# Long cross attention: two ScalarE casts of the keys' upper part, and the subtractions behind them, at other key tiles

## The edit

For every batch b from 2 on, the cast and the subtraction of chunk 1 of batch b + 3 move from tiles 0 and 1 to tiles 2 and 3. For every b from 1 on, those of chunk 0 of batch b + 4 move from tiles 10 and 11 to tiles 9 and 10. Chunk 2 stays at tiles 4 and 5.

```diff
                 if b + 3 < B and b:
-                    for ch, kt in ((0, 0), (1, 3), (2, 5)) if b == 1 else ((1, 0), (2, 4)):
+                    for ch, kt in ((0, 0), (1, 3), (2, 5)) if b == 1 else ((1, 2), (2, 4)):
                         f[kt].append(("high", b + 3, ch))
                         f[kt + 1].append(("low", b + 3, ch))
                 if b + 4 < B:
                     if b:
-                        f[10].append(("high", b + 4, 0))
-                        f[11].append(("low", b + 4, 0))
+                        f[9].append(("high", b + 4, 0))
+                        f[10].append(("low", b + 4, 0))
                     for ch in range(3) if b else ():
                         f[6 + 2 * ch].append(("keys", b + 4, ch))
                         f[7 + 2 * ch].append(("blend", b + 4, ch))
```

## The computation

```
q = rope((x_query @ Wq.T).reshape(B, T_q, h, d).transpose(0, 2, 1, 3))   # h = 16, d = 8, T_q = 56
k = rope((x_kv @ Wk.T).reshape(B, T_k, h, d).transpose(0, 2, 1, 3))      # T_k = 1500
v = (x_kv @ Wv.T).reshape(B, T_k, h, d).transpose(0, 2, 1, 3)
attn = softmax(einsum('bhqd,bhkd->bhqk', q, k) * SCALE)
out = einsum('bhqk,bhkd->bhqd', attn, v)...reshape(B, T_q, DIM) @ Wo.T
```

## The kernel as it stood

| | |
|---|---|
| time, median of 3 runs | 1400.84 us (1395.42 to 1401.84) |
| profiled execution: its own time | 1395.82 us |
| profiled execution: span | 1394.0 us |
| busy over the span: PE, DVE, ACT, POOL | 91%, 76%, 58%, 60% |
| busy from 700 to 1220 us (520 us): PE, DVE, ACT, POOL | 505.23, 435.44, 403.25, 382.48 us |
| granted TensorE clock from 700 to 1220 us | 1.00 |
| waits of PE's weight loads for the exponential (L2204), 700 to 1220 us | 81.7 us in 146 waits |
| waits of "low" (L2264) for "high" (L2188) on GpSimd, 700 to 1220 us | 46.7 us in 25 waits |
| issue to landing of the transfers with key_parts | 2.4 to 8.9 us, median 4.5 |

### Profiler output for the unedited kernel

One profiled execution on the slowest core, in us unless ns is written; L12 is line 12 of the kernel. 1 busy time (PEld: TensorE's weight loads), 2 busy tenths in 40 slices (PEclk: granted clock), 3 DMA queues, 4 the chain that ended last, 5 costly groups with the idle time before them and its releaser, 6 DMA issues.

```text
span 1394.0 us, 41872 instructions
## 1 busy us (share of the span) xinstructions
PE 1266.3 (91%) x17134; PEld 888.4 (64%) x17134; DVE 1065.1 (76%) x1817; ACT 802.1 (58%) x1760; POOL 840.3 (60%) x839
## 2 busy tenths in 40 slices
PE   6887999999996998578999999999999999988998
PEld 4556787778983666245565666656656656565986
DVE  6795676766668887776878888888888887886556
ACT  2541435346662343156777777777778777777541
POOL 6675232262568566677677786776777867765033
PEclk9887999999997999889999999999999999999999
DMA  5000900014521404646865565465565555546112
GB/s 140 2 1 22 290 3 2 2 40 142 148 57 27 74 23 78 137 112 123 174 119 145 119 129 136 109 147 126 113 145 130 118 137 99 123 84 183 44 48 55
DMA packets 84847, 136.15 MB, mean 98 GB/s; under 512 B 19809, under 2 KB 68322, under 8 KB 81314
## 3 DMA queue, kind: packets, MB, share of 16 engines
q1 hardware_dynamic: 80946, 125.87, 38.6%
q0 software_dynamic: 3712, 7.61, 1.9%
HBM read 98.38 MB, written 40.76 MB: 100 GB/s over the span
## 4 chain that ended last, share of the span: by engine, by line
PE 43%; ACT 7%; DVE 3%; issue 3%; POOL 3%; DMA 2%; SPq 0%; POOLq 0%; ACTq 0%; DVEq 0%
PE ps L2032 9%; PE ps L2048 8%; PE ps L1994 6%; PE ps L1985 6%; PE ps L2008 4%; ACT ARENA L2204 3%; ACT ARENA L2188 2%; PE ps L2510 2%; PE ps L2474 2%; DVE ARENA L2125 2%; PE ps L2521 1%; POOL ARENA L2253 1%; PE ps L2057 1%; PE ps L2484 1%; ACT ARENA L2195 1%
## 5 line engine op out<-in xcount | busy, mean ns | idle before, releaser
L2125 DVE TENSOR_REDUCE ARENA<-ps 112x2 f32<-112x1000 f32 x384 | 456.4, 1197 | 110.7 <-PE ps L2008 108.5
L2204 ACT ACTIVATE ARENA<-ps 125x448 f32<-125x448 f32 x768 | 375.8, 546 | 107.0 <-PE ps L2032 104.4
L2253 POOL TENSOR_TENSOR ARENA<-ARENA 64x500 f32<-64x500 f32 x192 | 219.8, 1145 | 33.3 <-ACT ARENA L2182 8.8
L2032 PEld LDWEIGHTS ps<-ARENA 64*125 64x125 bf16 x3072 | 122.4, 133 | 144.3 <-ACT ARENA L2204 96.7
L2048 PE MATMUL ps<-ARENA 125*17 125x112 f32 x6144 | 210.0, 262 | 0.1
L2032 PE MATMUL ps<-ARENA 64*125 64x112 bf16 x3072 | 167.0, 227 | 29.8 <-ACT ARENA L2204 24.0
L2048 PEld LDWEIGHTS ps<-ARENA 125*17 125x17 f32 x6144 | 129.1, 97 | 57.2 <-issue 48.0
L2008 PE MATMUL ps<-ARENA 64*112 64x500 bf16 x768 | 153.0, 383 | 11.9 <-DVE ARENA L2125 8.9
L130 POOL TENSOR_TENSOR rs<-rs,mhalf 128x1 f32<-128x1 f32 x96 | 70.9, 740 | 122.1 <-DVE rs L125 121.8
L2259 POOL TENSOR_TENSOR ARENA<-ARENA 128x500 f32<-128x500 f32 x96 | 135.1, 1407 | 7.5
L2264 POOL TENSOR_TENSOR ARENA<-ARENA 128x500 bf16<-128x500 f32 x96 | 105.0, 1094 | 55.9 <-ACT ARENA L2188 55.9
(11 more groups left out here) (331 smaller groups left out, 2375.4 us busy)
## 6 DMA issues: line engine op xcount, KB each, us to landing
ARENA<-key_parts SPq DMA_DIRECT2D x192, 187.5 KB, 4.9
ARENA<-in_ctxT SPq DMA_DIRECT2D x96, 250.0 KB, 3.3
key_parts<-ARENA SPq DMA_DIRECT2D x64, 375.0 KB, 3.8
slots<-in_c_blank SPq DMA_DIRECT2D x2, 1472.0 KB, 12.8
results<-ARENA SPq DMA_DIRECT2D x42, 64.0 KB
last_slots<-in_c_blank SPq DMA_DIRECT2D x1, 2144.0 KB, 12.0
ARENA<-in_L_ffn_W SPq DMA_DIRECT2D x1, 2048.0 KB, 8.8
ARENA<-in_L_ffn_W SPq DMA_DIRECT2D x4, 512.0 KB, 9.8
```

The costliest lines, as they stand in the source:

```text
L2032: m = e.matmul(ps[0:KT, b1[h], 112 * g:112 * g + 112], KS[b % 4][r, g, KT * kt:KT * kt + KT], Q1[r, b % 2, 112 * g:112 * g + 112], start=T ...
L2125: e.tensor_reduce(mxp[0:112, b % 2, 2 * g:2 * g + 2, ch], ps[0:112, b1:b1 + 2, 0:500], AX, ALU.max) \
L2204: e.activation(Pb[0:KT, n % NP_, 448 * h:448 * h + 448], ps[0:KT, b1[h], 0:448], ACT.Exp, bias=0.0, scale=1.0).then_inc(exped.sem, 1)
L2253: e.tensor_tensor(T2[r:r + 64, :], T0[64 - r:128 - r, n % 2, :], sin[64 - r:128 - r, sl], ALU.mult) \
```

## Forecast, written ahead of the run

ScalarE and TensorE were taken as nearly balanced from about 620 us on. 0.53 + 0.15 - 0.25 = 0.43 us a batch, times 27, gave 11.6 us: 1400.8 + 11.6 = 1412.4, predicted as 1412 us, range 1401 to 1425.

## Measured

The kernel now needs 1.6% more time.

| | before | after |
|---|---|---|
| time, median | 1399.43 us (10 runs, 1385.58 to 1405.06) | 1421.27 us (10 runs, 1407.52 to 1422.50) |
| ratio, after to before | | 1.0161, 95% interval 1.0126 to 1.0197 |
| profiled execution, span | 1394.0 us | 1419.3 us |
| mean period of a batch, 4th to 25th period | 21.43 us | 22.19 us |

The kernel is slower by 1.6%. The period, the time from one batch to the next, is read from the starts of ScalarE's copy L2216, which stands at tile 1 once in every batch: the fourth and the twenty-sixth of them are at 705.89 and 1177.31 us before, at 709.83 and 1198.09 us after, with 22 periods between them. Over the 27 batches with a moved cast, 0.77 us each are 20.7 us, nearly the whole difference of the medians.

The account below looks back on a forecast made before the run.

Parts of the forecast that it names:

- ScalarE and TensorE are nearly balanced: From about 620 us on, a batch of twelve key tiles takes 21.25 us; ScalarE delays over half a microsecond reach TensorE.
- Tile 10's exponentials start 1.35 and 1.0 us late: At tile 9 ScalarE stands still 1.6 and 1.2 us for GpSimd's sum of blend 0, then casts, delaying tile 10's exponentials.
- The cast gone from tile 10 gives back 0.5 to 0.65 us: Before tile 11's exponentials, the cast's absence from tile 10 returns 0.5 to 0.65 us.
- the lag of 0.53 us a batch: After tiles 10 and 11, the next batch starts 0.7 and 0.35 us late, 0.53 us on average.
- The lag repeats in each batch: GpSimd's start hangs on the halving of tile 7, on ScalarE too, so each batch lags again.
- Tile 0 gives back 0.25 us: Moving tile 0's cast to tile 2 should give back about 0.25 us at tile 0.
- Tile 2 costs 0.15 us: The cast arriving at tile 2, where ScalarE has little slack either, should cost 0.15 us.
- The sum was 0.43 us a batch: Per batch 0.53 + 0.15 - 0.25 = 0.43 us, times 27 batches, 11.6 us slower.
- The way to the other side: If GpSimd's sum came in time, tile 9's gap hides the cast: 0.6 us saved a batch, 16 us; faster: chance 0.06.

## Review

### Why the prediction was right in direction and range, and short in size

The kernel took 1421.3 us, 21.8 us more than before. The main cause is one wait: the cast that moved from tile 10 to 9 needs a sum that GpSimd finishes 1.2 to 1.6 us after ScalarE is through with tile 9's exponentials, and the next exponentials, which ScalarE takes in order, stand behind it. With that cast made to read a table that is always ready, in the same place, the period of a batch fell from 22.19 to 21.15 us, below the 21.43 us of the kernel before. With that cast's move alone it was 22.14 us, and the other cast's move alone, from tile 0 to 2, gave 21.49 us and no difference in the time (ratio 1.0008). The direction and the main wait were forecast; the size was not: 11.6 of the 21.8 us were forecast, and the range, which reached up to 1425 us, was wide enough to hold the time.

The steps of the prediction, one by one:

- ScalarE and TensorE are nearly balanced, so a ScalarE delay reaches TensorE. Held: TensorE's score matmuls of tile 11 stall 0.94 us where they had not stalled. The 21.25 us that were given for a batch are 21.43 us over 22 periods; the forecast did not use them.
- Tile 10's exponentials start 1.35 and 1.0 us late, in the two kinds of batch that alternate. Held: 1.35 and 0.98 us. This number came from two rows of the kernel before alone, the end of the sum and the end of the exponentials. The Trainium skill ("TensorE: Matmul & The Clock Gate", section "Architectural detail: the array is 16× 32×32, not 1× 128×128") calls ScalarE's queue strict first in, first out; the trace agrees, since in the whole stretch ScalarE idles 1.29 or 1.67 us ahead of the cast while the scores of tile 10, finished at 924.03 + 0.44 us, lie ready from before the sum's end at 924.94.
- The cast gone from tile 10 gives back 0.5 to 0.65 us, and the sum took 0.65. This is the step that was mis-sized: 0.44 us came back in both kinds of batch. The prediction followed ScalarE's side alone. On TensorE's side only a stall of 0.39 us stood between tile 11 and the next batch; once it was gone, TensorE's own 1.79 us of matmuls were the limit. In the kernel that only waits for the sum and leaves the cast at tile 10, the same stretch was shorter by 0.40 us too: the lag and the missing cast draw on one reserve, which the forecast took as the cast's to give. Against the lag of 0.53 us a batch that was forecast for tiles 10 and 11 together, 1.20 - 0.44 = 0.76 us were measured in the mean of 21 batches.
- The lag repeats in each batch, since GpSimd's start hangs on a ScalarE step of tile 7. Held: in the changed kernel the wait came back in each of the 22 periods, mostly 1.29 and 1.67 us in turn, and GpSimd idled some 2.6 and 2.4 us in turn for that ScalarE step, as before the change.
- Tile 0 gives back 0.25 us. Held: 0.26 us in the mean of 21 batches.
- Tile 2 costs 0.15 us. Short: 0.26 us in the same mean, as much as tile 0 gave back.
- The sum was 0.43 us a batch and 11.6 us in all. The mean period grew by 0.77 us, which over 27 batches are 20.7 us. Of the 0.34 us that were missing, 0.21 us are the give-back at tile 10 and 0.11 us the cost at tile 2.
- The way to the other side, that the sum comes in time, was priced at 1385 us. With the sum's wait taken away the kernel took 1393.5 us (span of its profiled execution 1386.9 us). The period fell by 0.28 us where 0.6 us had been forecast. In the mean of 21 batches the give-back at tile 10 was 0.43 in place of the 0.5 us of this sum, tile 0 gave back 0.24 us, and tile 2 cost 0.31 in place of 0.15 us. Another 0.06 us came from a wait for the landing of the previous batch's write. In the changed kernel that wait does not show in the 22 periods, where the wait for the sum ends later.

The spans of the two profiled executions are 25.3 us apart, some 5 us more than 27 longer periods explain. Part of that belongs to the TensorE clock of that one execution: the 26th period was 27.96 us long, against 24.07 us before and 24.99 us with the cast at tile 9 moved alone, where the granted clock was 1.00 throughout. Between 1204 and 1208 us it was 0.60 (most of that stretch at the lower of the two levels, 1.2 GHz), and eight matmuls of the values took 2.07 us in place of 1.14 us. TensorE had been busy in all of the 4 us before. Windows of full and lowered clock for the changed kernel:

```profile
1204.00:1208.00 4.00, 4.00 (x44) 2.99 (x42) 1.70 (x3) 2.05 (x5) 0.00 (x0) 0.60 0.00 0
1208.00:1219.00 11.00, 9.68 (x157) 5.21 (x151) 9.71 (x13) 7.70 (x18) 7.80 (x8) 1.00 0.68 185
```

The columns are the window and its length, then the busy us of PE, PEld, DVE, ACT and POOL with their instructions, the granted clock, the DMA share and GB/s. Such drops also occur without the change's wait: with only the other cast moved, from tile 0 to 2, the clock was 0.85 from 681 to 715 us. What brings them on in one execution and not in another was not tried.

### What to carry to other kernels

An idle gap on an engine that works in order hides a step only if the wait for the step's input and the step itself both fit into it. So read two rows before moving one: when the engine is free, and when the producer ends. Their difference and the step's own duration, less the gap, are what everything behind the step will pay: here 1.2 or 1.6 us and 0.61 us, less 0.82 us.

What a removed step gives back has to be read on the engine that it was holding up. Here it was close to that engine's stall (0.44 us given back, a stall of 0.39 us) and not the 0.61 us of the step. And where a step leaves one pair of tiles and enters another of the same slack, as from tile 0 to tile 2, expect nothing.

### What the runs showed of the hardware

GpSimd's sum of blend 1 grew from 1.76 to 2.61 us in nearly every batch, though its shape and data did not change. ("Blend" is the rotation of one chunk of keys; blend 1 is that of the second chunk.) The timelines of VectorE show what lies beside it. Before:

```profile
937.53 1.76 POOL L2259 TENSOR_TENSOR ARENA<-ARENA 128x500 f32<-128x500 f32 x1
937.52 0.66 DVE L2118 TENSOR_TENSOR ARENA<-ARENA 128x500 f32<-128x500 f32 x1
```

After, first this sum, then the sum of blend 0 in another batch:

```profile
905.19 2.61 POOL L2259 TENSOR_TENSOR ARENA<-ARENA 128x500 f32<-128x500 f32 x1
906.02 0.67 DVE L2118 TENSOR_TENSOR ARENA<-ARENA 128x500 f32<-128x500 f32 x1
...
945.58 1.25 POOL L2259 TENSOR_TENSOR ARENA<-ARENA 128x500 f32<-128x500 f32 x1
945.97 1.39 DVE L2118 TENSOR_TENSOR ARENA<-ARENA 128x500 f32<-128x500 f32 x1
```

Beside the sum of blend 1, VectorE's product, which like the sum reads two operands from SBUF, took 0.66 and 0.67 us. GpSimd's sum, 1.25 us where nothing of the kind runs beside it, took 0.51 us longer when the two began together and 1.36 us longer when the product began 0.83 us after it. In both cases it ended 1.11 us after the product. The Trainium skill ("SBUF — State Buffer", section "Who interferes with whom") has a VectorE instruction with two SBUF inputs contend with a GpSimd instruction that reads SBUF. The trace agrees. The same section calls the shared pair of ports an exclusive lock and has issue order decide who blocks. The sum of blend 0 fits that: it began 0.39 us ahead of the product, kept its 1.25 us, and the product took 1.39 us in place of 0.67 and ended 0.53 us after the sum. The sum of blend 1 does not by the records: it began 0.83 us ahead, and yet it was the sum that grew. Both forms come back in nearly every batch. Spans on GpSimd are rough in a profile, so the order in which the two took the ports may not be the order of the records; which it was stays open. None of this shows in the time of a batch: the sum of blend 1 is longer, and no ScalarE instruction of the steady batches waits for it. No run isolated it.
